# Projections and stacking copies by chunks of four heads, on two queues, in the lead-in of a graph attention layer

### Which function is being tuned?

```python
# x: (8, 1024, 384), adj: (8, 1024, 1024), 12 heads of 32, all fp32
def gnn(h, adj, Wq, bq, Wk, bk, Wv, bv, beta):
    q = split_heads(h @ Wq + bq); k = split_heads(h @ Wk + bk); v = split_heads(h @ Wv + bv)
    scores = einsum('bhqd,bhkd->bhqk', q, k) / sqrt(32)
    adj_e = adj[:, None, :, :]
    scores = scores + beta * adj_e
    scores = where(adj_e > 0, scores, -9e15)
    probs = softmax(scores, axis=-1)
    out = einsum('bhqk,bhkd->bhqd', probs, v)
    return out.transpose(0, 2, 1, 3).reshape(b, n, 384)
h = maximum(layernorm(x), 0.0)
return x + gnn(h, adj, Wq, bq, Wk, bk, Wv, bv, beta)
```

### Which lines change?

K and Q blocks are projected in the order K half 0, Q, K half 1 by chunks of four heads (`BLOCK_ORDER`). A copy moves both halves of K for one head; those of Q's first half for chunks 0 and 1 are issued by GpSimd, the others by SyncE. The stages of K lie in three buffers, one for each chunk, and unit 4 and unit 8 wait for the copies that free them. The x tiles of the first half are loaded one by one ahead of the weights, Wk and Wq come in two pieces, the biases come as rows that TensorE turns, and the low part of Wv is taken on VectorE. The values are projected last, one of them more after the first scores, and five further warm-up matmuls stand between the turns of h.

```diff
--- before.py
+++ after.py
@@ -49,6 +49,12 @@
 INVERT_AT, WEIGH_AT, MOVE_AT, TURN_AT, DIVIDE_AT = 3, 2, 10, 11, 13
 STEPS = UNITS + DIVIDE_AT
 
+K0, K1, Q0, Q1 = range(4)
+BLOCK_ORDER = ((K0, 0), (Q0, 0), (K0, 1), (K1, 0), (Q0, 1), (K1, 1), (K0, 2), (K1, 2), (Q0, 2),
+               (Q1, 0), (Q1, 1), (Q1, 2))
+FIRST_OF_HALF1 = BLOCK_ORDER.index((K1, 0))
+TURN_DURING = BLOCK_ORDER.index((K0, 1))
+W_PIECES = ((0, 1), (1, KC))
...
-X_TILES = ((0, 1), (1, 2), (2, TPH), (TPH, 6), (6, NT))
+WARM_AFTER = (0, 4, 0, 1)
+X_TILES = ((0, 1), (1, 2), (2, 3), (3, TPH), (TPH, 6), (6, NT))
...
         with ExitStack() as early:
             wk = sb("wk", [P, 2, KC, D], early)
+            k_stage = [sb("k_stage0", [P, 2, N], early)]
             hT0 = sb("hT0", [P, 2, KC, TPH, P], early)
             wv = sb("wv", [P, 2, KC, D], early)
-            q0_parts = sb("q0_parts", [P, 2, KC, CW], early)
-
+            k_stage += [sb("k_stage1", [P, 2, N], early)]
+            sb("unused", [P, CW], early)
             hT1 = sb("hT1", [P, 2, KC, TPH, P], early)
             wq = sb("wq", [P, 2, KC, D], early)
-            k0_parts = sb("k0_parts", [P, 2, KC, CW], early)
-
-        x_place = xb[:].rearrange("p t d -> p (t d)").rearrange("p (s c n) -> p s c n", s=2, c=KC)
-        stage = [k0_parts, x_place, q0_parts, x_place]
+            k_stage += [sb("k_stage2", [P, 2, N], early)]
+
+        q_stage = xb[:].rearrange("p t d -> p (t d)").rearrange("p (c s n) -> p c s n", s=2, c=KC)
         with ExitStack() as units:
             prob = [sb(f"prob{i}", [P, N], units) for i in range(P_SLOTS)]
             pT = [sb(f"pT{i}", [P, NT, PAIR, P], units) for i in range(T_SLOTS)]
 
-        pT = pT[-2:] + pT[:-2]
+        pT = pT[:4] + pT[-1:] + pT[4:-1]
+
+        def stage(s, c, part):
+
+            return k_stage[c][:, part, CW * s:CW * (s + 1)] if s < Q0 else q_stage[:, c, part]
...
 
         block = ctx.enter_context(nc.Block())
 
+        def stack_q0(queue, c, j):
+
+            for g, (_, b) in enumerate(TERMS):
+                queue.dma_start(qs[HD * g:HD * (g + 1), GH * c + j, :],
+                                stage(Q0, c, b)[HD * j:HD * (j + 1)]).then_inc(st_q0[c][j], DMA)
+
         @block.sync
...
-            for i in range(3):
+            def load_w(i, src, ld, n):
+                cols = slice(P * W_PIECES[n][0], P * W_PIECES[n][1])
+                sp.dma_start(w_raw[i][:, :, cols], src.rearrange("(c p) n -> p c n", p=P)[:, :, cols]).then_inc(ld, DMA)
+
+            for i in range(4):
                 load_x(i)
-            load_w(0, Wk, wk_ld)
-            load_x(3)
+            load_w(0, Wk, wk_ld[0], 0)
+            load_w(1, Wq, wq_ld[0], 0)
+            for i, src in enumerate((bk, bq)):
+                sp.dma_start(b_rows[KC * i:KC * (i + 1), :], src.rearrange("(c p) -> c p", p=P)).then_inc(b_ld, DMA)
             load_x(4)
-            load_bias(b_k, bk, bk_ld)
-
-            load_w(2, Wv, wv_ld)
-            load_w(1, Wq, wq_ld)
+            load_x(5)
+            load_w(0, Wk, wk_ld[1], 1)
+            load_w(1, Wq, wq_ld[1], 1)
+            sp.dma_start(w_raw[2][:], Wv.rearrange("(c p) n -> p c n", p=P)).then_inc(wv_ld, DMA)
             sp.dma_start(nbeta[:], beta.rearrange("(o n) -> o n", o=1).to_broadcast([P, 1])).then_inc(beta_ld, DMA)
-            load_bias(b_q, bq, bq_ld)
             for t in range(DVE_MASKS):
                 sp.dma_start(adj_early[t][:], adj[P * t:P * (t + 1), :]).then_inc(adj_early_ld, DMA)
             sp.dma_start(b_v[:], bv.rearrange("(o n) -> o n", o=1).to_broadcast([P, D])).then_inc(bv_ld, DMA)
 
...
-            def stack(s, j):
-
-                is_k, half = s < 2, s % 2
-
-                if s < 3:
-                    sp.wait_ge(kq_lo, (s + 1) * KC)
-                else:
-                    sp.wait_ge(late_lo, KC)
-                for g, parts in enumerate(TERMS):
-                    rows = slice(HD * g, HD * (g + 1))
-                    to = ks[rows, j::GH, CW * half:CW * (half + 1)] if is_k else qs[rows, j::GH, :]
-                    sp.dma_start(to, stage[s][HD * j:HD * (j + 1), parts[0 if is_k else 1]]).then_inc(st_ld[s][j], DMA)
-
-            for s, j in STACKS:
-                if s == 2 and j == 0:
-
-                    sp.wait_ge(wk_lo, KC)
-                    sp.wait_ge(wq_lo, 1)
-                    sp.wait_ge(wv_lo, 1)
-                stack(s, j)
+            def stack_k(c, j):
+                for g, (a, _) in enumerate(TERMS):
+                    sp.dma_start(ks[HD * g:HD * (g + 1), GH * c + j, :],
+                                 k_stage[c][HD * j:HD * (j + 1), a]).then_inc(st_k[c][j], DMA)
+
+            for c in range(KC):
+                sp.wait_ge(kq_lo, BLOCK_ORDER.index((K1, c)) + 1)
+                for j in range(GH):
+                    stack_k(c, j)
+            sp.wait_ge(kq_lo, BLOCK_ORDER.index((Q0, KC - 1)) + 1)
+            for j in range(GH):
+                stack_q0(sp, KC - 1, j)
+
+            def stack_q1(j):
+                for g, (_, b) in enumerate(TERMS):
+                    sp.dma_start(qs[HD * g:HD * (g + 1), j::GH, :],
+                                 q_stage[HD * j:HD * (j + 1), :, b]).then_inc(st_q1[j], DMA)
 
...
@@ -308,14 +331,24 @@
             invert_std(1)
 
             for c in range(KC):
-                pool.wait_ge(wk_hi, c + 1)
+                if c == 1:
+                    invert_std(2)
+                pool.wait_ge(wk_hi, piece(c) + 1)
                 cols = slice(P * c, P * (c + 1))
                 nc.gpsimd.tensor_tensor(wk[:, 1, :, cols].bitcast(f32r), w_raw[0][:, :, cols], wk[:, 0, :, cols],
                                         ALU.subtract).then_inc(wk_lo, 1)
-            invert_std(2)
             load_adj(DVE_MASKS)
-            pool.wait_ge(wv_hi, 1)
-            nc.gpsimd.tensor_tensor(wv[:, 1].bitcast(f32r), w_raw[2][:], wv[:, 0], ALU.subtract).then_inc(wv_lo, 1)
+
+            for c in range(KC - 1):
+                pool.wait_ge(kq_lo, BLOCK_ORDER.index((Q0, c)) + 1)
+                if c == 0:
+
+                    pool.wait_ge(wk_lo, KC)
+                    pool.wait_ge(wq_lo, len(W_PIECES))
+                else:
+                    pool.wait_ge(wv_lo, 1)
+                for j in range(GH):
+                    stack_q0(pool, c, j)
...
-            split_wk(0)
-            for t in range(TPH):
-                split_h(t)
-            for c in range(1, KC):
-                split_wk(c)
-            act.wait_ge(wv_ld, DMA)
-            nc.scalar.copy(wv[:, 0].bitcast(f32r), w_raw[2][:]).then_inc(wv_hi, 1)
-
             def stage_high(m):
-                s, c = divmod(m, KC)
+                s, c = BLOCK_ORDER[m]
                 act.wait_ge(kq_mm, m + 1)
                 if m == 0:
-                    act.wait_ge(bk_ld, DMA * KC)
-                if s == 1 and c == 0:
-                    act.wait_ge(ht_mm, NT)
-                if s == 2 and c == 0:
-                    act.wait_ge(c_neg, 2)
-                if s == 3 and c == 0:
+                    act.wait_ge(b_moved, 2)
+                if s == Q1:
                     for j in range(GH):
-                        act.wait_ge(st_ld[1][j], STACKED)
-                nc.scalar.activation(stage[s][:, 0, c].bitcast(f32r), kq_bank(m), ACT.Identity,
-                                     bias=(b_k if s < 2 else nbq)[:, c:c + 1]).then_inc(kq_hi, 1)
-
+                        act.wait_ge(st_q0[c][j], STACKED)
+                nc.scalar.activation(stage(s, c, 0).bitcast(f32r), kq_bank(m), ACT.Identity,
+                                     bias=(b_k if s < Q0 else nbq)[:, c:c + 1]).then_inc(kq_hi, 1)
+
+            split_h(0)
+            split_h(1)
+            split_wk(0)
+            split_h(2)
+            split_h(3)
+            split_wq(0)
+            split_wk(1)
             stage_high(0)
-            act.wait_ge(wq_ld, DMA)
-            nc.scalar.activation(wq[:, 0].bitcast(f32r), w_raw[1][:], ACT.Copy, scale=-SCALE).then_inc(wq_hi, 1)
+            split_wq(1)
             stage_high(1)
             for t in range(TPH, NT):
                 split_h(t)
-            for m in range(2, EARLY_BLOCKS):
+            stage_high(2)
+            act.wait_ge(wv_ld, DMA)
+            nc.scalar.copy(wv[:, 0].bitcast(f32r), w_raw[2][:]).then_inc(wv_hi, 1)
+            for m in range(3, EARLY_BLOCKS):
                 stage_high(m)
...
@@ -428,6 +463,10 @@
                 act.wait_ge(t_done[half], u + 1)
                 if u >= 2 * GROUP_UNITS:
                     act.wait_ge(pv_done, u // GROUP_UNITS - 1)
+                if u in (4, 8):
+
+                    for j in range(GH):
+                        act.wait_ge(st_k[u // 4][j], STACKED)
                 nc.scalar.copy(pT[u // PAIR % T_SLOTS][:, TPH * half:TPH * (half + 1), u % PAIR],
...
-            for t in range(TPH):
-                normalise(t)
-            statistics(TPH)
-            for t in range(TPH):
-                split_h(t)
-            for t in range(TPH + 1, NT):
```

(154 more changed lines are left out.)

### What does the profiler show before the change?

How to read it: one execution, slowest core, us unless ns; L and a number is a source line. 1 busy time by engine, 2 the same in 40 slices (tenths; PEclk the granted TensorE clock), 3 DMA queues, 4 the chain that set the end, 5 groups by cost and what they waited for, 6 DMA issues and landing times.

```text
span 265.1 us, 5262 instructions; the slowest of 8 cores (263.0 to 265.1 us)
## 1 busy us (share of the span) xinstructions
PE 245.9 (93%) x1980; PEld 178.4 (67%) x1980; DVE 207.7 (78%) x372; ACT 185.1 (70%) x329; POOL 79.9 (30%) x54
## 2 busy tenths in 40 slices
PE   7499999268999999999999999999999999999994
PEld 7377899156876676766766667667677676676652
DVE  2769763318688889899898898988989988899851
ACT  1354320408798888978988889888888888798830
POOL 2280085101117802969310177861000010100101
PEclk9869999859999999999999999999999999999998
DMA  6971899999000020020235741101100000030001
GB/s 144 309 246 73 193 221 189 175 221 194 21 0 2 0 82 0 0 83 2 79 120 121 148 93 29 55 2 59 62 0 4 1 0 2 0 121 0 2 2 61
DMA packets 12458, 20.67 MB, mean 78 GB/s; under 512 B 2192, under 2 KB 6800, under 8 KB 12432
## 3 DMA queue, kind: packets, MB, share of 16 engines
q1 hardware_dynamic: 11568, 17.18, 26.5%
q0 software_dynamic: 864, 3.15, 4.3%
HBM read 9.31 MB, written 1.57 MB: 41 GB/s over the span
## 4 chain that ended last, share of the span: by engine, by line
PE 78%; SPq 6%; DMA 6%; DVE 3%; issue 3%; ACT 3%; POOL 0%; DVEq 0%
PE ps_t L686 36%; PE ps_o L705 18%; PE ps_s L674 16%; SPq L258 6%; DMA ks<-xb 3%; PE ps_s L641 3%; DMA xb<-in_x 2%; PE ps_o L641 2%; PE ps_o L713 1%; PE ps_o L654 1%; DVE xb L477 1%; ACT prob L424 1%; PE ps_o L617 1%; DVE pT L560 1%; ACT xb L395 0%
## 5 line engine op out<-in xcount | busy, mean ns | idle before, releaser
L424 ACT ACTIVATE prob<-prob,nmax 128x1024 f32<-128x1024 f32 x96 | 110.6, 1152 | 37.2 <-DVE nmax L551 36.9
L551 DVE CUSTOM_DVE_ANT_0 prob<-ps_s,mask 128x1024 f32<-128x1024 f32 x96 | 116.1, 1210 | 8.2 <-PE ps_s L674 8.2
L686 PE MATMUL ps_t<-ident,prob 128*128 128x128 f32 x768 | 114.0, 278 | 0.9 <-DVE pT L560 0.6
L686 PEld LDWEIGHTS ps_t<-ident,prob 128*128 128x128 f32 x768 | 85.7, 140 | 43.2 <-issue 24.2
L560 DVE COPY pT<-ps_t 128x512 f32<-128x512 f32 x98 | 67.4, 689 | 25.6 <-PE ps_t L686 24.3
L674 PE MATMUL ps_s<-ks,qs 96*128 96x512 f32 x192 | 67.9, 435 | 8.9 <-issue 8.9
L431 ACT COPY pT<-ps_t 128x512 f32<-128x512 f32 x94 | 54.1, 576 | 3.0 <-PE ps_t L686 2.4
L705 PE MATMUL ps_o<-pT,v 128*32 128x256 f32 x768 | 51.0, 385 | 0.0
L325 POOL TENSOR_TENSOR x_res<-o_sb,x_res 128x256 f32<-128x256 f32 x11 | 8.0, 728 | 109.8 <-DVE o_sb L575 109.8
L674 PEld LDWEIGHTS ps_s<-ks,qs 96*128 96x128 f32 x192 | 30.0, 192 | 10.4 <-issue 9.7
L705 PEld LDWEIGHTS ps_o<-pT,v 128*32 128x32 f32 x768 | 20.2, 109 | 16.3 <-issue 7.5
(11 more groups left out here) (54 smaller groups left out, 122.4 us busy)
## 6 DMA issues: line engine op xcount, KB each, us to landing
adj_t<-in_adj POOLq DMA_DIRECT2D x6, 512.0 KB, 3.6
ks<-k_parts SPq DMA_DIRECT2D x12, 192.0 KB, 4.0
ks<-xb SPq DMA_DIRECT2D x12, 192.0 KB, 7.8
qs<-q_parts SPq DMA_DIRECT2D x12, 192.0 KB, 8.0
qs<-xb SPq DMA_DIRECT2D x12, 192.0 KB, 3.2
x_res<-in_x SPq DMA_DIRECT2D x4, 384.0 KB, 3.7
xb<-in_x SPq DMA_DIRECT2D x3, 384.0 KB, 9.0
out<-x_res SPq DMA_DIRECT2D x3, 384.0 KB, 2.5
```

The costliest lines, as they stand in the source:

```text
L424: nc.scalar.activation(p[:], p[:], ACT.Exp, bias=nmax[pair % 2][:, s, h:h + 1], scale=-1.0, accum_out=rsum[pair % 2][:, s, h:h + 1]).then_ ...
L551: nc.vector.tensor_tensor_reduce(out=prob[u % P_SLOTS][:], in0=ps_s[:, b:b + 2, :], in1=mask[t % (2 * PAIR)][:].rearrange("p (a n) -> p a ...
L686: last = nc.tensor.transpose(ps_t[half][:, 0, P * k:P * (k + 1)], prob[u % P_SLOTS][:, cols], ident[:])
```

### What were the times without the change?

| quantity | value |
|---|---|
| median time | 266.72 us (lowest 266.62) |
| profiled execution | 266.84 us |
| span of the slowest core | 265.1 us (263.0 to 265.1) |
| TensorE matmul busy | 245.9 us (93%) |
| VectorE busy | 207.7 us (78%) |
| ScalarE busy | 185.1 us (70%) |
| GpSimd busy | 79.9 us (30%) |
| copies `ks<-xb`, issue to landing | 7.8 us, 192 KB each |

### Faster or slower?

The kernel now needs 4.4% less time.

The changed kernel takes 254.88 us (median; 254.59 to 255.10) against 266.67 us for the kernel before, measured beside it: a ratio of 0.9561, 95% interval 0.9543 to 0.958, or 11.8 us less. One of the four executions of the kernel before took 284.37 us, in the slower state of the chip, and is left out of the ratio. The span of the slowest core goes from 265.1 us to 253.2 us. Each profile is of its own run's slowest core, core 0 before and core 2 after.

What follows compares the result with a forecast made beforehand. The prediction took stacking copies, not TensorE, to bound the kernel where the change acts. Wait 7.4, stall 1.50, clock 1.4 and front 0.8 us gained, 0.7 us lost: together 10.4 us, for 256.3 us, range 252.8 to 260.2.

Steps and rivals of the forecast that it cites:

- The wait of 7.4 us goes: At the end of projection, about 48 us, TensorE's 7.4 us wait for the first scores was to vanish.
- The copies for the first scores land near 41 us, in time: One chunk of K (1.5 MB) and 192 KB of Q were to land near 41 us, before projection ends near 46 us.
- The later stall of 1.5 us goes: The 1.50 us stall at 65.21 us, which ends as the last copies land, was to vanish.
- The clock stays up, 1.4 us: The score pair (1.19 us against 0.46 later) and the 2.49 us value projection were to save 1.4 us together.
- The value projection behind the first scores costs 0.7 us: One more value projection after the first scores, mostly inside waits for the maximum; half of it, 0.7 us, counted as lost.
- The lead-in gains 0.8 us: At the front of the kernel, earlier x and four tiles normalised in twos were to save 0.8 us.
- All stacking copies are paced by traffic of 200 GB/s: Stacking copies' queue: 192 KB in 0.96 us, about 200 GB/s, so traffic sets the pace; about 7 MB through near 62 us.
- The way to the other side, GpSimd's issues at twice 0.69 us: GpSimd's 24 issues run twice as slow, masks and biased values come late, K chunks starve, scores wait: 269 us.

### Why was the prediction right in the time, and what it had wrong?

The forecast was 256.3 us, within 252.8 to 260.2, from 266.7 us; 254.9 us was measured. The main cause of the gain is this. Before, scores of head 1 could not run until 24 stacking copies of 192 KB each (4.6 MB) had landed, because a copy of K carried one head of each of the three chunks but only half of the nodes, and the whole first half went first. TensorE stood still for 7.4 us on the slowest core and for 6.1 us or more on all eight. Now a copy holds one head: 12 copies of K of 128 KB and 6 of Q of 64 KB (1.9 MB) are enough for heads 0 and 1. They are the first in their queues, and a second queue issues 24 of the 72 copies. The wait is gone on all eight cores. It takes both parts. With the copies of K in chunk order and a late start the kernel took 256.7 us; with those same copies head by head across the chunks it took 274.1 us (one execution). With the new cut and order but all 72 copies on one queue it took 264.6 us, and the old cut on two queues took 267.2 us, the same as the kernel before.

- **The wait of 7.4 us goes: right in size, wrong in place.** The prediction had TensorE wait for the first scores once all projections were done, until a copy of K landed after 8.96 us in flight. The trace shows the first two units scored at 45.4 and 47.4 us, and the wait ahead of the third unit, until a copy of Q for head 1 landed at 55.3 us; that copy of K had landed at 52.4 us. The term holds: those scores started at 55.41 us before and at 46.59 us after, 8.8 us earlier, of which 1.3 us come from the lead-in and 7.4 from the wait.
- **The copies for the first scores land near 41 us, in time: right.** The last of the twelve of K's first chunk landed at 40.0 us, and the first scores ran at 42.5 us, not near 46 us.
- **The later stall of 1.5 us goes: right on the slowest core.** Between the fourth unit and the seventh the gain grows from 10.2 to 11.9 us. On the other seven cores the stall was 0 to 0.9 us.
- **The clock stays up, 1.4 us: right.** After the idle time a pair of score matmuls took 1.19 us and a value projection 2.49 us; now they take 0.53 and 1.59 us, 1.56 us less together. The Trainium skill, in "TensorE: Matmul & The Clock Gate", What's actually happening, describes a gate that passes half of the pulses of a 2.4 GHz clock when the engine was idle. The trace agrees: TensorE went idle at 48.0 us, the granted clock was 0.50 (1.2 GHz) from 52 to 58 us and 1.00 (2.4 GHz) from 60 us on.
- **The value projection behind the first scores costs 0.7 us: wrong, it costs nothing.** Its work is the same at either place, and TensorE has no wait from 42.5 to 57.9 us. That is 0.7 of the 1.4 us by which the forecast fell short.
- **The lead-in gains 0.8 us: too little.** Between the two slowest cores it was 1.3 us, between the medians of all eight 2.2 us (35.9 to 33.7 us). The prediction had left the five warm-up matmuls out. Without them the value projections began 0.5 us later on the slowest core and 1.1 us later in the median. On the slowest core they keep the clock at 1.00 from 12 to 18 us, where it was 0.54 in the kernel before, and the first block takes 2.9 us, where it takes 4.2 us without them. Much of that ends there in another wait: VectorE, started by an x tile that lands at 11.8 us, sets the path until 23.6 us. The rest of the lead-in's gain was not taken apart.
- **All stacking copies are paced by traffic of 200 GB/s: wrong on one queue, near enough on two.** The whole argument used bytes. On one queue, 12 copies took 7.3 to 7.5 us at 64 KB as at 128 KB, and the DMA engines were busy 42% of the time with the smaller. 72 of them need 47 us of issue, from 26.1 to 73.4 us, and the last landed at 75.0 us, when ScalarE had waited 6.9 us to overwrite the buffer it reads. With both queues at work (30 to 36 us) the DMA engines were busy 97% of the time at 235 GB/s, so there bytes do set the pace. The prediction came out well because the change did have the second queue, not because it had seen what for; that much was luck.
- **The way to the other side, GpSimd's issues at twice 0.69 us, did not come about.** They took 0.52 us on average, 5.9 and 6.4 us for twelve. Masks and biased values were in time: from the first scores at 42.5 us to the first product with V at 68.8 us TensorE's one wait of over 0.1 us was 0.33 us, for a copy by ScalarE.

The Trainium skill says, in "DMA: Bandwidth & Descriptors", Issuing engines are not separate DMA queues, that issuing on several engines "will only save the time on the sequencer it takes to initiate the DMA, which is usually small relative to the DMA itself". For copies of 192 KB the runs agree: the second queue alone gave a ratio of 1.0005. For those of 64 KB that time was not small: one queue started a copy every 0.61 us, while the DMA engines were busy for 42% of it, about 0.26 us a copy (an estimate, 0.42 of 0.61 us). To issue 24 of the 72 copies elsewhere was worth about 9.3 us, by the ratios of 0.9909 and 0.9561.

What stays open: whether a larger or separate buffer for the late Q blocks would make one queue enough was not tried. The trace of the run with one queue names that buffer as its one long wait, but no run took it away. Nor was the new cut put into the old order of projections: the buffers that the first units reuse do not allow it as they lie.

### What carries over to other kernels?

Count two budgets for a row of DMA copies: bytes over the traffic rate, and issues times the time of one; cutting copies finer moves them from the first to the second. Order and cut them by what the first consumer needs, and look at who next writes the buffers they read: the last copy of a long queue can hold up an engine in order long after the first consumer is served. To find what a wait is for, look up which unit stands behind it: here two units had run before it.

### What did the runs show of the hardware?

- On one queue SyncE took 0.57 to 0.6 us for most issues between two SBUF places, with 0.04 us between issues, at 64 KB and at 128 KB alike; GpSimd 0.50 us for 64 KB and 0.55 us for 192 KB. Copies of 192 KB took 0.95 us on SyncE's queue, held by traffic at 200 GB/s, and 1.76 us each while GpSimd issued copies of the same size beside them.
- A copy of 64 KB landed 2.0 us after its issue, one of 128 KB 2.3 us after, with the queues nearly empty; under full traffic 192 KB took a median of 7.8 to 10.3 us.
- With the five warm-up matmuls in the gaps of the turns the granted clock from 12 to 15 us was 1.00 on six of eight cores and 0.53 and 0.55 on the other two; without them it was 0.50 to 0.53 on all eight. After an idle stretch of 15.5 us TensorE ran at 0.50.
